# Extra tiles in nested Ifs, and identity matmuls ahead of the last layer 3 and during the last maximum

**Profiler page.** One profiled execution on the slowest core, in us unless ns is written; L12 is line 12 of the kernel. 1 busy time (PEld: TensorE's weight loads), 2 busy tenths in 40 slices (PEclk: granted clock), 3 DMA queues, 4 the chain that ended last, 5 costly groups with the idle time before them and its releaser, 6 DMA issues.

```text
span 535.7 us, 12073 instructions
## 1 busy us (share of the span) xinstructions
PE 480.8 (90%) x3905; PEld 457.0 (85%) x3906; DVE 314.6 (59%) x490; ACT 313.2 (58%) x595; POOL 222.7 (42%) x351
## 2 busy tenths in 40 slices
PE   7937499999999999999999999999999999983364
PEld 2217499999999999999999999999999999983353
DVE  3688745477346744764377444853774763434866
ACT  5734664575547755854478446845875754458353
POOL 5000524465445444654345444653544653431300
PEclk9968599999999999999999999999999999996559
DMA  8569608215111241151112311151111137543208
GB/s 274 232 228 310 209 21 311 84 50 195 54 55 39 76 159 44 54 196 49 49 39 78 157 49 49 39 209 46 39 39 39 55 124 239 172 117 98 78 27 288
DMA packets 27872, 62.55 MB, mean 117 GB/s; under 512 B 3024, under 2 KB 19920, under 8 KB 26576
## 3 DMA queue, kind: packets, MB, share of 16 engines
q1 hardware_dynamic: 20384, 42.03, 22.5%
q0 software_dynamic: 6912, 18.88, 11.2%
q10 hardware_dynamic: 560, 1.44, 1.0%
HBM read 44.78 MB, written 13.37 MB: 109 GB/s over the span
## 4 chain that ended last, share of the span: by engine, by line
PE 78%; DVE 8%; DMA 6%; ACT 3%; issue 2%; POOLq 1%; SPq 1%; POOL 0%; DVEq 0%; ACTq 0%
PE bank L1145 19%; PE bank L1149 19%; PE bank L1146 19%; PE bank L1172 6%; PE bank L1173 6%; PE bank L1174 6%; DMA stage<-in_w 3%; PE bank L1157 3%; DVE room L1028 2%; DMA rows<-in_x,take_row 1%; DMA stage<-pair_rows 1%; POOLq L53 1%; SPq L355 1%; ACT stage L654 1%; DMA pair_rows<-y_both,put_now 1%
## 5 line engine op out<-in xcount | busy, mean ns | idle before, releaser
L611 ACT ACTIVATE bank<-bank,packed_sb 128x256 f32<-128x256 f32 x280 | 113.4, 445 | 161.0 <-PE bank L1149 147.8
L1145 PE MATMUL bank<-h1T_rounded,ring 128*128 128x256 f32 x560 | 139.1, 282 | 0.7 <-DVE h1T_rest L928 0.7
L1146 PE MATMUL bank<-h1T_rounded,ring 128*128 128x256 f32 x560 | 138.9, 281 | 0.0
L508 POOL DMA_INDIRECT pair_rows<-y_both,put_now x70 | 90.9, 1299 | 56.4 <-DVE y_both L955 30.9
L928 DVE TENSOR_TENSOR h2T_rest<-bank,h2T_rounded 128x512 fp32r<-128x512 f32 x70 | 47.7, 690 | 103.8 <-ACT h2T_rounded L614 102.9
L1145 PEld LDWEIGHTS bank<-h1T_rounded,ring 128*128 128x128 f32 x560 | 105.5, 188 | 1.3 <-issue 1.1
L1146 PEld LDWEIGHTS bank<-h1T_rounded,ring 128*128 128x128 f32 x560 | 105.3, 188 | 0.0
L1149 PE MATMUL bank<-h1T_rest,ring 128*128 128x256 f32 x560 | 89.3, 282 | 0.0
L492 POOL DMA_INDIRECT rows<-in_x,take_now x72 | 71.3, 990 | 41.2 <-POOL take_now L488 30.2
L1172 PE MATMUL bank<-ring,h2T_rounded 128*128 128x256 f32 (+1 forms) x280 | 83.0, 296 | 4.0 <-issue 4.0
L928 DVE TENSOR_TENSOR h1T_rest<-bank,h1T_rounded 128x512 fp32r<-128x512 f32 x70 | 48.3, 692 | 60.7 <-ACT h1T_rounded L614 60.6
(11 more groups left out here) (217 smaller groups left out, 712.4 us busy)
## 6 DMA issues: line engine op xcount, KB each, us to landing
stage<-in_w SPq DMA_DIRECT2D x8, 2048.0 KB, 7.6
slot<-in_xT SPq DMA_DIRECT2D x8, 512.0 KB, 9.6
ring<-ring SPq DMA_DIRECT2D x1, 4096.0 KB, 17.9
room<-in_x SPq DMA_DIRECT2D x8, 512.0 KB, 11.0
room<-pair_rows SPq DMA_DIRECT2D x4, 1024.0 KB, 5.6
stage<-pair_rows SPq DMA_DIRECT2D x4, 1024.0 KB, 5.4
out<-room SPq DMA_DIRECT2D x8, 512.0 KB, 4.3
rows<-in_x,take_now POOLq DMA_INDIRECT x72, 2.8
```

The lines of the kernel that those rows point to most:

```text
L508: nc.gpsimd.indirect_dma_start(pair_rows, bass.IndirectOffsetOnAxis(ap=put_now[h][:, 0:1].bitcast(U32), axis=0), y[h][:, :], None).then_in ...
L611: last = nc.scalar.activation(part, part, ACT.Relu, bias=bias[:, bass.ds(e * MK + (2 * b + m), 1)])
L1145: PE.matmul(dst, rounded, part, start=(k == 0), stop=False)
L1146: PE.matmul(dst, rest, part, start=False, stop=False)
```

**Timings so far.**

| what | value |
|---|---|
| time, median of 3 | 536.38 us |
| the profiled execution: its time, its span | 537.73 us, 535.7 us |
| TensorE matmuls, busy | 480.8 us, 90% of the span |
| VectorE, ScalarE, GpSimd, busy | 314.6, 313.2, 222.7 us |
| granted TensorE clock, last 4 of 40 slices, tenths of full | 6, 5, 5, 9 |
| chain of waits behind the last layer 3: adding b3 (L955) | 489.78 us, for 0.70 us |
| last scatter, second half, landing | 492.82 us, for 2.71 us |
| last high quarter read back (L401) | 495.60 us, for 5.45 us |
| its scaling on ScalarE (L654) | 501.07 us, for 3.31 us |
| its sum on GpSimd (L538) and maximum on VectorE (L1003) | 504.49 us for 4.74 us, 509.32 us for 2.30 us |
| first transposes and matmuls of the last layer (L1218, L1232) | 514.73 us for 1.05 us, 516.97 us for 1.90 us |
| VectorE writes the output (L1028, with L1018 between) | 518.89 us to 530.32 us |

**Task.**

```python
gate_w = jax.nn.softmax(gate, axis=-1)
topk_w, topk_i = jax.lax.top_k(gate_w, TOP_K)
h1 = jax.nn.relu(jnp.einsum('bsh,ehm->bsem', x, W1) + b1)
h2 = jax.nn.relu(jnp.einsum('bsem,emn->bsen', h1, W2) + b2)
out_e = jnp.einsum('bsen,enh->bseh', h2, W3) + b3
y = jnp.einsum('bseh,bse->bsh', out_e, cw)
...
i_scale = jnp.max(jnp.abs(y)) / 127.0
q_input = jnp.clip(jnp.round(y / i_scale), -128.0, 127.0)
out = x + jnp.einsum('bsk,ok->bso', q_input, q_weight) * w_scale * i_scale + bias
```

**Modification.** The 6 rounds of extra tiles become 2 rounds, and 4 more behind one `If`; in a round, the second `If` is inside the first. Ten identity matmuls into the first bank are put ahead of the last layer 3. The identity matmuls behind the loop become 32 in place of 10, and they wait for the scaling of the last high quarter in place of the low part.

```diff
         PEEL = 2
+        NEAR = E // 4
...
             more = eng.value_load(extra[0:1, 0:1], min_val=0, max_val=NT - FULL)
-            with eng.Fori(0, (NT - FULL) // 2) as pair:
+
+            def extra_pair(pair):
                 with eng.If(2 * pair < more):
                     body(2 * pair, FULL)
-                with eng.If(2 * pair + 1 < more):
-                    body(2 * pair, FULL + 1)
+                    with eng.If(2 * pair + 1 < more):
+                        body(2 * pair, FULL + 1)
+
+            with eng.Fori(0, NEAR) as pair:
+                extra_pair(pair)
+            with eng.If(more > 2 * NEAR):
+                with eng.Fori(NEAR, (NT - FULL) // 2) as pair:
+                    extra_pair(pair)
             body(more, FULL, True)
...
-            def keep_busy(n):
+            def keep_busy(n, dst=p_t0):
                 for _ in range(n):
-                    PE.matmul(p_t0[:, 0:P], ident[:, :], ident[:, :], start=True, stop=True)
+                    PE.matmul(dst[:, 0:P], ident[:, :], ident[:, :], start=True, stop=True)
...
                     transpose_rows(tile, n + 1)
+                if last:
+                    keep_busy(10, p_l1[0])
                 if later(tile, n, 1):
                     results(tile, n - 1, (tile + (n - 1)) % 2 if last else (n - 1) % 2)
...
-            pe.wait_ge(low_scaled, 4)
-            keep_busy(10)
+            pe.wait_ge(high_scaled, 1)
+            keep_busy(32)
             pe.wait_ge(amax_ready, 1)
```

**Predicted.** The end was taken as set by TensorE up to the last layer 2, then a chain from layer 3 to VectorE's output writes. Terms -3.4 + 2.2 - 1.8, about -3.0 us, gave 533.4 us, range 531.3 to 536.0.

**Outcome.** About level: a run takes 0.46% less time than it did.

| | before | after |
|---|---|---|
| time, median of 9 runs each | 536.64 us (535.98 to 539.13) | 534.27 us (533.24 to 535.76) |
| ratio, 95% interval | | 0.9954 (0.9938 to 0.9969) |
| span of the profiled execution | 535.7 us | 531.9 us |
| its own time | 537.73 us | 533.70 us |

The change makes the kernel 2.4 us faster, 0.5%. The spans of the two profiled executions are 3.8 us apart, more than the medians: the execution before took 1.1 us more than its median, the one after 0.6 us less.

What follows compares the result with a forecast made beforehand.

Steps and rivals of the forecast that it cites:

- Branches: Ahead of the last layer 3: 1.7 us of the rounds' branches lie on the path; identity matmuls start near 481.2 us.
- Layer 3 at full clock: Last layer 3, behind ten identity matmuls at full clock, ends near 486.1 us instead of 489.5: 3.4 us less.
- The later block: During the last maximum: 32 matmuls hold it up, 2.2 us lost in the sum; full clock behind gives back about 1.8.
- Slower after all: Ahead of layer 3: one staying jump holds most branch cost, identity matmuls run at half speed; about 538.0 us, slower 0.12.
- The sum: Whole kernel: -3.4 + 2.2 - 1.8, about -3.0 us, giving 533.4 us.
- the first part: Ahead of and through the last layer 3: fewer false Ifs and ten identity matmuls, 3.4 us less.

**Why the prediction was right, and where its sum was not.**

**The main cause.** What made the kernel faster is that TensorE no longer runs through the last four rounds of false `If`s: with 3 extra tiles the eight `If`s in them are all false, and one `If` ahead of them now skips them. (The nesting inside a round skips nothing in this data; that is counted from the code, and no run separates the two.) TensorE used to stand 3.96 us without work behind the last layer 2, and it began the last layer 3 1.7 us after the input was there. With the new loop alone it began 0.2 us after it. With the new loop alone, and a race between VectorE and GpSimd taken away in both kernels (GpSimd's last sum made to wait for VectorE's products), the time went from 536.90 to 535.04 us, 1.9 us; with the ten identity matmuls added it was 534.90, a difference that these runs do not resolve. In the profiled executions of the first two, the way from layer 3's input to its result fell from 6.56 to 3.65 us, half of that by the earlier start and half because the clock stayed full. The rounds of false `If`s were on the path, and nothing behind them (scatter, read-back, scaling, maximum) took the gain back: from layer 3's result to the end of the span the profiled kernels before and after both take 45.9 us, counted from adding b3 (535.7 less 489.78, and 531.9 less 486.00).

**Branches (predicted: 1.7 us on the path).** Right. I also expected the identity matmuls to start 0.9 us after layer 2, at 481.2 us; they followed without a gap, at 479.80 us in the changed kernel's profile. So the few branches left were through before layer 2's last matmul ended.

**Layer 3 at full clock (predicted: 3.4 us for this part, with the identity matmuls as the means).** In the two profiled executions it came out almost to the digit: 7.21 us from layer 3's input to its result before, 3.74 after, 3.5 us less. That is luck in part, since these executions lie 1.1 us above and 0.6 us below their medians; in the medians the part is worth 2.0 us (536.90 to 534.90 with the race taken away). The step that failed is that I took the clock's fall in one trace for the rule, and so laid the full clock, 2.6 of the 3.4 us, to the identity matmuls. The clock fell at 482.2 us there, 2.0 us behind the last matmul of layer 2. In other executions it fell 3.9 us behind layer 2 (the kernel before with GpSimd's sum made to wait), or 3.2 us behind it, when layer 3 had already begun (the new loop alone); later in the changed kernel it fell 5.0 us behind layer 3. The shorter idle time, 2.5 in place of 4.0 us, mostly does the work of the identity matmuls: with the new loop alone the clock held through layer 3 in one of two profiled executions and fell 0.7 us into it in the other. With the ten identity matmuls added it held in all five that were profiled, but layer 3 began 0.3 to 0.6 us behind its input in place of 0.2. In the medians the ten matmuls are worth 0.1 to 0.4 us, which these runs do not tell from nothing. That the kernel before paid less than the profiled 7.2 us in many executions is inferred from the medians and not shown; only two of its executions, with and without the wait, have a trace (7.21 and 6.56 us). The spans of single traces cannot settle it, because the input of the last layer 3 itself came anywhere between 481.3 and 483.4 us in the ten profiled executions.

The Trainium skill, page "TensorE: Matmul & The Clock Gate", section "What's actually happening", says that the activity check runs free of the kernel's start, so the point of change varies between runs. The falls measured here do vary, from 1.9 to 5.0 us behind the last matmul over all traces. For the point at which the clock rises the section gives a variation of 500 ns to either side; here the rise came 3.3 us behind the start of the work in one trace and 6.0 us in another, which is further apart, and the measurement decides.

**The later block, 32 identity matmuls during the last maximum (predicted: 2.2 us lost, 1.8 given back).** The mechanism was right and both sizes were off: 1.5 us lost to the hold-up of the maximum's transpose, 1.55 given back by the full clock. With this block put back to its old form the kernel took 534.61 us, a ratio of 0.9938 (0.9916 to 0.9960) to the kernel before beside the whole change's 0.9954: no difference that can be told. With 22 matmuls in place of 32 the hold-up went, and the kernel took 533.16 us, a ratio of 0.9906 (0.9884 to 0.9928). That is more than its trace accounts for, in which 0.7 us are won between the maximum and the first output write; the rest stays open.

**Slower after all (predicted: 538.0 us, if one jump that stays holds the branch time).** It didn't come, but half of it was seen: with the identity matmuls and the old loop, TensorE reached them 2.76 us after layer 2 and ran them at half clock, 4.63 us, in the profiled execution, and the kernel was no faster than before (ratio 1.0002, 0.9983 to 1.0021).

**The sum (predicted: 3.0 us less, measured: 2.4).** The gain of the first part was put 1.4 us too high (3.4 against 2.0 in the medians), and the later block 0.4 us too dear by the traces, which show it as a wash; by the medians with the race taken away (534.90 without it, 534.09 with it) it even gains something, but the intervals overlap. The two misses have opposite signs, so it is partly luck that the sum came within 0.6 us.

**What to carry to other kernels.**

Count the engine's idle time on "issue" behind a data-dependent loop, and subtract what it would wait for its input anyway: what is left is the price of the branches on the path. Here it was 1.7 us, and skipping the false rounds gave back all but 0.2 us of that wait. A granted clock read from one trace is one draw: before pricing a stretch at half clock, compare how long after the last matmul the clock fell elsewhere in the traces. Warming matmuls must end before the result they wait beside: 64 passes took 9.2 us where 7.5 us were free, and in that trace this ate the whole gain of the faster clock.

**What the runs showed of the hardware.**

A race of 0.1 us cost about 2 us in about a third of the executions of the kernel before. VectorE's products (the high part times its weight, plus the low part) read two operands from on-chip memory, and so does GpSimd's sum of the last quarter. What counted was the last of these products ahead of the sum. Where the product began 0.1 us ahead of the sum, it took its usual 0.48 us, and the sum 4.70 us (the kernel before). The sum took 4.49 to 4.52 us in the four traces in which it was made to wait for the product, and 4.70 to 4.88 us in the five in which it began while the product was under way, so it was held up a little. Where the product began 0.1 us behind the sum (one trace, ten identity matmuls with the old loop), it took 4.71 us, until the sum was done. VectorE's maximum, which reads one operand, ran beside the sum at its usual 2.29 us. Making the sum wait for the product removed the upper group of times (16 of 45 runs of the kernel before at 538.3 us or more; none of 12 with the wait, at 537.7 us at most). Without the wait, 4 of 12 runs with the new loop alone stand in such a group, and none of 21 with the ten identity matmuls added to it; why stays open. The Trainium skill, page "SBUF — State Buffer", section "SBUF: two separate sides", says that a VectorE operation with two such inputs and a GpSimd operation that reads there take a shared pair of ports as an exclusive lock, and that the second fully blocks; the 4.71 us agree.

The clock's fall came between 1.9 and 5.0 us behind the last matmul in these traces. Its rise came 3.3 us after work began again in one trace (last layer 3 of the kernel before, with GpSimd's sum made to wait), 5.0 us in another (the first transposes of the last layer in the kernel before) and 6.0 us in a third (ten identity matmuls with the old loop). Two executions with the same idle time of 2.51 us ahead of layer 3 (the new loop alone, without and with the wait) therefore differ by 1.5 us: 5.17 and 3.65 us from its input to its result.
